# Last stage of an eight-core decoder kernel: biases through TensorE, silu from the bank, new orders

**Trace summary.** The page is one execution under the profiler, slowest core; times in us unless marked ns, Lnnn a source line. Parts: engine busy times, 40 slices in busy tenths (PEclk is TensorE's granted clock), DMA queues, the critical chain, the costliest instruction groups (busy, mean ns, idle before and its releaser), DMA issues.

```text
span 208.8 us, 4218 instructions; the slowest of 8 cores (207.6 to 208.8 us)
## 1 busy us (share of the span) xinstructions
PE 189.8 (91%) x1459; PEld 139.3 (67%) x1468; DVE 148.6 (71%) x392; ACT 124.6 (60%) x305; POOL 63.3 (30%) x91
## 2 busy tenths in 40 slices
PE   8699989999999999799969897999999999988981
PEld 8455554477755689588858797797876645457760
DVE  0098477683486926872777979896698769999983
ACT  2047776687788936415688483645384979870550
POOL 6031373337102003401427524404706270201021
PEclk9999999999999999999999999999999999999999
DMA  3979999960050059500000000000006300000001
GB/s 58 278 179 298 323 314 258 276 181 3 9 191 5 2 143 279 185 0 3 0 0 0 0 3 2 3 0 2 0 3 120 106 3 0 2 5 0 0 3 50
DMA packets 9365, 17.17 MB, mean 82 GB/s; under 512 B 4256, under 2 KB 6560, under 8 KB 8320
## 3 DMA queue, kind: packets, MB, share of 16 engines
q1 hardware_dynamic: 9344, 16.90, 28.6%
HBM read 16.63 MB, written 0.26 MB: 81 GB/s over the span
## 4 chain that ended last, share of the span: by engine, by line
PE 67%; DVE 16%; issue 6%; ACT 4%; DMA 3%; POOL 2%; SPq 0%; POOLq 0%; DVEq 0%; ACTq 0%
PE bank L582 9%; PE bank L575 9%; PE bank L655 6%; PE bank L610 4%; PE bank L541 4%; PE bank L715 4%; PE bank L748 3%; DVE kdiag L1079 3%; DMA w_self<-in_self_qkv 3%; PE bank L600 3%; PE bank L673 2%; PE bank L486 2%; PE bank L555 2%; PE bank L726 2%; PE bank L717 2%
## 5 line engine op out<-in xcount | busy, mean ns | idle before, releaser
L1085 DVE TENSOR_REDUCE row_max<-bank 128x4 f32<-128x512 f32 x48 | 31.7, 682 | 10.9 <-PE bank L575 10.2
L869 ACT ACTIVATE probs<-bank,row_max 128x128 f32<-128x128 f32 x112 | 33.6, 376 | 6.6 <-DVE row_max L1085 5.6
L876 ACT COPY probsT<-bank 128x512 f32<-128x512 f32 x48 | 27.9, 595 | 12.4 <-PE bank L582 10.9
L582 PE MATMUL bank<-ident,probs 128*128 128x128 f32 x192 | 28.7, 279 | 0.3 <-ACT probs L861 0.2
L1425 POOL TENSOR_TENSOR rs<-var,minus_half 128x1 f32<-128x1 f32 x12 | 7.2, 599 | 65.2 <-DVE var L1169 65.2
L582 PEld LDWEIGHTS bank<-ident,probs 128*128 128x128 f32 x192 | 21.4, 142 | 7.8 <-ACT probs L861 3.6
L575 PE MATMUL bank<-kdiag,qkT 64*128 64x512 f32 x80 | 22.6, 641 | 0.1
L465 PE MATMUL bank<-ones 128*128 128x128 f32 x126 | 17.8, 294 | 1.0 <-POOL ones L1356 1.0
L465 PEld LDWEIGHTS bank<-ones 128*128 128x128 f32 x126 | 16.7, 208 | 1.8 <-POOL ones L1356 1.0
L1410 POOL TENSOR_TENSOR kdiag<-qkT,cross_mask 128x512 f32<-128x512 f32 x16 | 16.3, 1042 | 2.0 <-ACT qkT L827 2.0
L1094 DVE TENSOR_TENSOR probs<-bank,row_max 128x512 f32<-128x512 f32 x20 | 13.7, 686 | 1.7 <-PE bank L582 0.8
(11 more groups left out here) (207 smaller groups left out, 395.6 us busy)
## 6 DMA issues: line engine op xcount, KB each, us to landing
raw<-in_lat_o SPq DMA_DIRECT2D x1, 2048.0 KB, 20.1
w_lora_w<-in_lora_w SPq DMA_DIRECT2D x1, 1280.0 KB, 20.2
raw<-in_lat_kv SPq DMA_DIRECT2D x1, 1024.0 KB, 9.1
w_lora_w<-in_lat_q SPq DMA_DIRECT2D x1, 1024.0 KB, 13.3
w_lora_w<-in_lora_w SPq DMA_DIRECT2D x1, 1024.0 KB, 6.1
raw<-in_bit_gate SPq DMA_DIRECT2D x1, 1024.0 KB, 7.7
raw<-in_bit_val SPq DMA_DIRECT2D x1, 1024.0 KB, 10.4
raw<-in_bit_out SPq DMA_DIRECT2D x1, 1024.0 KB, 14.0
```

Of the source, the lines that this page charges most:

```text
L582: mm = pe.transpose(s_bank(ph, s, g)[:, j * T:(j + 1) * T], probs[:, g % 2, j, :], ident[:, :])
L869: nc.scalar.activation(probs[:, g % 2, j, :], s_bank(ph, s, g)[:, j * T:(j + 1) * T], ACT.Exp, bias=row_max[:, slot(ph, s, g), j:j + 1]).t ...
L876: nc.scalar.copy(probsT[:, g % 2, :, :].rearrange("p h t -> p (h t)"), s_bank(ph, s, g)[:, :]).then_inc(sem["pT_sb"], 1)
L1085: V.tensor_reduce(row_max[:, slot(ph, s, g), :], s_bank(ph, s, g)[:, :].rearrange("p (h t) -> p h t", h=HG), AX_X, ALU.max, negate=True).t ...
```

**Starting point.**

| quantity | before |
|---|---|
| three runs | 211.43, 234.64 and 210.58 us, median 211.43 us |
| profiled execution, its own time | 210.67 us |
| its span on the slowest core | 208.8 us (207.6 to 208.8 over the eight) |
| busy, share of the span | PE 91%, DVE 71%, ACT 60%, POOL 30% |
| chain that ended last | PE 67%, DVE 16%, issue 6%, ACT 4%, DMA 3%, POOL 2% |
| granted TensorE clock, per core | 0.994 to 1.000 |

**Computes.**

```python
def bit_linear(x, w, b):
    gamma_x = jnp.clip(jnp.max(jnp.abs(x), axis=-1, keepdims=True), 1e-05, None)
    scale_x = 127.0 / gamma_x
    x_dq = jnp.clip(jnp.round(x * scale_x), -128.0, 127.0) / scale_x
...
    gamma_w = jnp.clip(jnp.mean(jnp.abs(w)), 1e-05, None)
    w_dq = jnp.clip(jnp.round(w / gamma_w), -1.0, 1.0) * gamma_w
...
    return jnp.einsum('bsd,hd->bsh', x_ste, w_ste) + b
gate = jax.nn.silu(bit_linear(x, gate_w, gate_b))
val = bit_linear(x, val_w, val_b)
return bit_linear(gate * val, out_w, out_b)
```

**Modification.** The bias no longer goes through VectorE. GpSimd multiplies the two bias tiles, once for both sequences, by a weight scale (scale_rows). ScalarE makes a diagonal matrix from the identity and the row's quantisation scale (diagonal). TensorE multiplies the two in f32 into each of the four banks (GB) before GV accumulates on top. ScalarE takes silu from the bank with the row scale as its scale, and VectorE's product reads the value bank directly. The steps gate and value of VectorE and the tile of values go. The banks of k are read by silu and by the product, and l's GB waits for these. All four orders are written anew, also for the earlier stages.

```diff
     "PE": (
...
-        "j.PT2 j.PT3 i.y j.S3 j.PV2 j.PT4 j.PO0 j.PT5 j.PV3 j.PT6 j.PV4 j.PV5 j.PT7 j.PV6 k.xqT j.PO1 j.PV7 j.PO2 "
-        "k.GV0 k.GV1 k.GV2 j.oT0 k.warm3 j.y k.GV3 k.warm15 l.xqT k.warm2 l.GV0 l.GV1 l.GV2 l.GV3 k.warm4 k.hT0 "
-        "k.warm9 k.hT1 k.y l.warm5 l.hT0 l.hT1 l.warm1 l.y"),
+        "j.PO2 k.GB2 j.oT0 k.GB0 k.xqT j.y k.GB1 k.GV0 k.GV1 k.GV2 k.GB3 k.GV3 k.warm2 l.GB1 l.GB2 l.xqT l.GB0 "
+        "l.GV0 l.GV1 l.GV2 l.GB3 l.GV3 k.hT0 k.warm3 k.hT1 k.y l.warm5 l.hT0 l.hT1 l.warm1 l.y"),
     "ACT": (
...
+        "j.X12 j.X13 j.PT4 j.PT5 j.X14 j.ov1 j.PT6 j.PT7 k.diag j.ov2 j.oT0 k.xqT k.gate0 k.gate1 l.diag l.xqT "
+        "l.gate0 k.round0 l.gate1 k.round1 k.hT0 k.hT1 l.round0 l.round1 l.hT0 l.hT1"),
     "DVE": (
...
+        "i.xn j.o0 k.quant0 k.quant1 k.quant2 j.rec1 i.ternary7 j.o1 j.rec2 j.o2 k.quant3 i.ternary8 j.y j.stats "
+        "j.aggr j.var j.xn l.quant0 l.quant1 l.quant2 k.hidden0 l.quant3 k.hidden1 k.hscale0 k.hscale1 l.hidden0 "
+        "k.round0 l.hidden1 k.round1 l.hscale0 l.hscale1 k.y k.stats l.round0 k.aggr l.round1 k.var k.xn l.y "
+        "l.stats l.aggr l.var l.xn"),
     "POOL": (
...
+        "h.norm h.Q0 h.Q1 h.vl h.Q2 i.kx h.Q3 g.var i.q i.K0 i.qT i.K1 i.K2 i.K3 j.kx h.var j.qT j.K0 j.q j.K1 "
+        "k.rows0 j.K2 k.rows1 j.K3 i.var k.residual j.var l.residual k.var l.var"),
...
+                def GB(s, r, ph=ph):
+
+                    e, q = r // 2, r % 2
+                    pe.wait_ge(rows_scaled, 2)
+                    pe.wait_ge(sem["r_sb"], ph.at("r_sb", s))
+                    if s == 0:
+                        pe.wait_ge(sem["pT_sb"], cross1.at("pT_sb", NB - 1))
+                    else:
+                        name = "h_ready" if e else "silu"
+                        pe.wait_ge(sem[name], ph.at(name, s - 1, q))
+                    pe.matmul(bank[r][:, :], inv_scale[:, s, :], bit_rows[e][:, q * 512:(q + 1) * 512],
+                              start=True, stop=False)
...
-                                       start=(c == 0), stop=(c == DC - 1))
+                                       start=False, stop=(c == DC - 1))
...
+                def diagonal(s, ph=ph):
+                    act.wait_ge(sem["quant"], ph.at("quant", s, 3))
+                    nc.scalar.activation(inv_scale[:, s, :], ident[:, :], ACT.Copy,
+                                         scale=q1[:, s, 3:4]).then_inc(sem["r_sb"], 1)
...
                 def gate(s, q, ph=ph):
-                    act.wait_ge(sem["gpre"], ph.at("gpre", s, q))
-                    nc.scalar.activation(g_act[s][:, q * 512:(q + 1) * 512], g_pre[s][:, q * 512:(q + 1) * 512],
-                                         ACT.Silu).then_inc(sem["silu"], 1)
+                    act.wait_ge(sem["quant"], ph.at("quant", s, 6))
+                    act.wait_ge(sem["gv_ps"], ph.at("gv_ps", s, q))
+                    nc.scalar.activation(g_act[s][:, q * 512:(q + 1) * 512], bank[q][:, :], ACT.Silu,
+                                         scale=q1[:, s, 4:5]).then_inc(sem["silu"], 1)
...
-                def gate(s, q, ph=ph):
...
-                    V.scalar_tensor_tensor(out=g_pre[s][:, cols], in0=bank[q][:, :], scalar=q1[:, s, 4:5],
-                                           in1=w["bit_bg"][:, cols], op0=ALU.mult, op1=ALU.add).then_inc(sem["gpre"], 1)
...
-                def value(s, q, ph=ph):
...
-                    V.scalar_tensor_tensor(out=val[s][:, cols], in0=bank[2 + q][:, :], scalar=q1[:, s, 5:6],
-                                           in1=w["bit_bv"][:, cols], op0=ALU.mult, op1=ALU.add).then_inc(sem["val"], 1)
...
-                    V.tensor_tensor(hid[s][:, cols], g_act[s][:, cols], val[s][:, cols],
-                                    ALU.mult).then_inc(sem["h_ready"], 1)
+                    V.scalar_tensor_tensor(out=hid[s][:, cols], in0=bank[2 + q][:, :], scalar=q1[:, s, 5:6],
+                                           in1=g_act[s][:, cols], op0=ALU.mult, op1=ALU.mult).then_inc(sem["h_ready"], 1)
...
+                def scale_rows(s, e, ph=ph):
+                    if e == 0:
+                        pool.wait_ge(weights_in[ph.index], weight_count[ph.index])
+                        pool.wait_ge(wsum, 2)
+                    P.tensor_tensor(bit_rows[e], bit_rows[e], gamma[:, 1, e:e + 1].to_broadcast([T, F]),
+                                    ALU.mult).then_inc(rows_scaled, 1)
```

More of the change, by code:

```diff
@@ L87 @@
         "a.warm11 a.xT a.warm3 a.qk a.warm4 a.qkT a.warm4 a.v a.S0 b.xT a.warm2 b.qk a.S1 a.PT0 b.qkT a.PT1 a.PV0 "
[14 rows of a table removed]
-    "ACT": (
[13 rows of a table removed]
-    "DVE": (
[6 rows of a table removed]
-        "e.var f.zT e.xn f.W0 g.down g.norm f.W1 f.D0 g.Q0 g.Q1 f.A f.D1 g.R0 g.Q2 f.y f.stats f.aggr f.var g.Q3 "
[8 rows of a table removed]
-        "l.hscale1 k.y k.stats l.round0 k.aggr l.round1 k.var k.xn l.y l.stats l.aggr l.var l.xn"),
[14 rows of a table added]
+    "ACT": (
[13 rows of a table added]
+    "DVE": (
[6 rows of a table added]
+        "e.var e.xn f.W0 g.down g.norm f.W1 f.D0 g.Q0 g.Q1 f.A f.D1 g.R0 g.Q2 f.zT f.y f.stats f.aggr f.var g.Q3 "
[8 rows of a table added]
+        "l.stats l.aggr l.var l.xn"),
     "POOL": (
[L134 to L137, removed]
+        "a.K0 a.v a.K1 b.K0 c.kx b.K1 c.K0 b.v a.var c.qT c.q c.K1 c.K2 c.K3 d.kx b.var d.q d.K0 d.K1 d.qT d.K2 "
+        "d.K3 c.var e.xT d.var e.D0 e.D1 e.var g.down g.norm g.Q0 f.D0 f.xT f.D1 g.Q1 g.Q2 f.var g.vl g.Q3 h.down "
+        "h.norm h.Q0 h.Q1 h.vl h.Q2 i.kx h.Q3 g.var i.q i.K0 i.qT i.K1 i.K2 i.K3 j.kx h.var j.qT j.K0 j.q j.K1 "
+        "k.rows0 j.K2 k.rows1 j.K3 i.var k.residual j.var l.residual k.var l.var"),
 }
@@ L192, in build_decoder @@
         if ph.kind == "bit":
-            ph.signals(quant=8, xqT_ps=1, xqT_sb=1, gv_ps=4, gpre=2, silu=2, val=2, h_ready=2, hquant=5,
+            ph.signals(quant=8, xqT_ps=1, xqT_sb=1, gv_ps=4, silu=2, h_ready=2, r_sb=1, hquant=5,
                        h_round=2, hq_ready=2, hT_ps=2, hT_sb=2)
@@ L329, in build_decoder @@
         g_act = [kd[s][:, F:2 * F] for s in range(NB)]
-        val = [kd[s][:, 2 * F:3 * F] for s in range(NB)]
         hid = [kd[s][:, 3 * F:4 * F] for s in range(NB)]
@@ L352, in build_decoder @@
         w["bit_bv"] = w_vo[:, 4:8, :].rearrange("p h c -> p (h c)")
+        bit_rows = (w["bit_bg"], w["bit_bv"])
+        inv_scale = sb("inv_scale", [T, NB, T])
         sem = {name: ctx.enter_context(nc.semaphore(name)) for name in totals}
@@ L368, in build_decoder @@
         filled, zeroed = semaphore("filled"), semaphore("zeroed")
+        rows_scaled = semaphore("rows_scaled")
         tables, angles, table_sin = semaphore("tables"), semaphore("angles"), semaphore("table_sin")
@@ L765, in GV @@
                         pe.wait_ge(wsum, WSUM_STEPS)
[L767 to L771, removed]
                     for c in range(DC):
@@ L794, in _ @@
                     "ru": ru, "zT": zT_step, "spread": spread_step, "H": H, "D": Dl, "A": A_step, "Y": Y,
-                    "xqT": xqT_step, "GV": GV, "hT": hT_step}
+                    "xqT": xqT_step, "GB": GB, "GV": GV, "hT": hT_step}
             walk("PE", phases, steps)
@@ L956, in _ @@
                     "wabs": weight_abs, "H": lambda s, q, f=hidden: f(s, 0, q), "D": lambda s, q, f=hidden: f(s, 1, q),
-                    "xqT": xqT_step, "gate": gate, "round": round_step, "hT": hT_step}
+                    "diag": diagonal, "xqT": xqT_step, "gate": gate, "round": round_step, "hT": hT_step}
             walk("ACT", phases, steps)
@@ L1295, in quant, with hidden @@
                                             ALU.mult).then_inc(sem["quant"], 1)
-                def gate(s, q, ph=ph):
+                def hidden(s, q, ph=ph):
                     cols = slice(q * 512, (q + 1) * 512)
                     dve.wait_ge(sem["quant"], ph.at("quant", s))
-                    dve.wait_ge(sem["gv_ps"], ph.at("gv_ps", s, q))
-                    V.scalar_tensor_tensor(out=g_pre[s][:, cols], in0=bank[q][:, :], scalar=q1[:, s, 4:5],
-                                           in1=w["bit_bg"][:, cols], op0=ALU.mult, op1=ALU.add).then_inc(sem["gpre"], 1)
-                def value(s, q, ph=ph):
-                    cols = slice(q * 512, (q + 1) * 512)
-                    dve.wait_ge(sem["gv_ps"], ph.at("gv_ps", s, 2 + q))
-                    V.scalar_tensor_tensor(out=val[s][:, cols], in0=bank[2 + q][:, :], scalar=q1[:, s, 5:6],
-                                           in1=w["bit_bv"][:, cols], op0=ALU.mult, op1=ALU.add).then_inc(sem["val"], 1)
-                def hidden(s, q, ph=ph):
-                    cols = slice(q * 512, (q + 1) * 512)
-                    dve.wait_ge(sem["silu"], ph.at("silu", s, q))
-                    dve.wait_ge(sem["val"], ph.at("val", s, q))
-                    V.tensor_tensor(hid[s][:, cols], g_act[s][:, cols], val[s][:, cols],
-                                    ALU.mult).then_inc(sem["h_ready"], 1)
```

(10 more changed lines are left out.)

**Effect.** Change in run time: -0.52%.

The changed kernel took 210.16 us (median of 20 runs), the kernel before 211.43 us. The ratio is 0.9948 with a 95% interval of 0.9931 to 0.9965: 0.5% faster, some 1.1 us. The ratio is of the fast runs alone, as two of the 20 runs of each kernel fell in a slower state and took over 228 us. The profiled execution shows the same span on the slowest core, 208.8 us, as before, because the start of a core varies more than the change is worth. So the span is cut into stretches that begin after the start. The first ends are the start of the sum z on VectorE (the last step before each normalisation) of units g, j and l; the start of the first stretch is that of unit a's second score matmul, up to which TensorE's order is the same in both kernels.

A forecast was written before the change was run, and what follows sets the result against it. It took TensorE to bound the kernel up to the last stage and VectorE within it. With the last stage even within 0.5 us and 0 to 1 us won by the orders, it gave 210.3 us, range 208.8 to 212.0.

The forecast's parts named there:

- a last stage that comes out even: Last stage: VectorE's queue is replaced by TensorE's, giving back the 2.8 us, so its length stays within 0.5 us.
- Up to the last stage the kernel is bound by TensorE: Stages before the last: TensorE sets the time, busy 32.19 of 33 us in the second cross attention.
- VectorE sets the pace in the last stage: Last stage: after unit l's last GV, bank reads of 1.40 and 1.40 us and products of 1.28 us precede the row maximum.
- VectorE's bank reads of unit l go, 2.8 us: Last stage: without the two reads, VectorE alone would reach the row maximum up to 2.8 us earlier.
- TensorE's eight f32 matmuls: Last stage: eight GB of 512 columns at 0.9 to 1.0 us each are added to TensorE's queue.
- the six f32 matmuls behind j's output matmuls: TensorE after j.y: six GB of 0.95 us, 5.7 us, within 9.8 us of work up to l's last GV.
- GpSimd's two tiles: GpSimd's two added tiles of 1024 columns cost about 2 us each and fit into its idle time.
- The new orders of the earlier stages: Stages before the last: the new orders win only TensorE's small gaps, an estimated 0 to 1 us.
- The strongest way to the other side: Last stage: GB2 of l waits for k's product, holding l's transpose; TensorE ends 1.5 us later, for 212.5 us.

**Why the prediction was right, and where it failed.**

The prediction said 210.3 us, even within 2%; the time was 210.16 us, 0.5% faster. That the two agree within 0.14 us is in part luck. Its terms were a last stage that comes out even, within 0.5 us, and 0 to 1 us from the orders; their middle is 0.5 us, so 210.9 us, and nothing in it adds up to the 1.1 us that 210.3 stands for. Below, the sum of a unit is the start of VectorE's addition z, the last step before that unit's normalisation.

The main cause of the 0.5%: not the lighter arithmetic as such. The last stage from j's sum to l's sum is 16.41 us before and 16.42 us after. The 1.12 us come from the orders ahead of it, 0.48 us from the first stages and 0.65 us between the sums of units g and j (45.56 us before, 44.91 now). With the old arithmetic in the same late orders, units g to j took 44.71 us, even shorter than in the change, but the last stage 19.52 us. With the old arithmetic and the new orders only up to the middle of unit j, units g to j took 45.92 us, longer than before. So the second part comes from the places of the steps, and what the new arithmetic does is to let k's matmuls and VectorE's steps stand behind j's sum without making the end later. Only this one way to put k's old steps behind j's sum was tried, and the old arithmetic with the late rounding step alone was not; so it stays open how much of the 0.65 us the old arithmetic could have had.

Step by step:

- "Up to the last stage the kernel is bound by TensorE": true of the busy time, but not at every unit's sum. The changed kernel with one rounding step of VectorE (1.23 us) put back ahead of i's sum took 0.62 us more from h's sum to i's, and that sum then waited 0.65 us for VectorE with its product ready. That VectorE sets the pace in the last stage: so in the trace of before, where VectorE was busy 6.62 of 7 us. The bank reads of unit l did not follow its last matmul, though: they began at 194.21 us, while its matmuls ran from 193.41 to 195.08, and it was VectorE's own queue that placed them.
- VectorE's bank reads of unit l go, 2.8 us, and TensorE's eight f32 matmuls give them back, so the last stage comes out even: right. The forecast had one such matmul at 0.9 to 1.0 us, and it took 0.90; l's last matmul was to end near 197.5 us, and ended at 197.55; the row maximum was to start at 198.6 to 199 us, and started at 198.70. Two errors cancel in the time of l's last matmul: the six f32 matmuls behind j's output matmuls took 5.4 us and not 5.7, and TensorE stood still for 0.43 us ahead of unit l's, waiting for the diagonal, which the sum did not have. That this is what happened, and not that either cost nothing, was shown by leaving the eight matmuls out: j's sum to l's sum then took 15.18 us and the kernel 0.9867 of before. The 2.8 us were an upper bound, of which 1.23 us would have been had.
- GpSimd's two tiles cost about 2 us each and fit into its idle time: 1.89 us each, and true of the changed kernel. With the old orders ahead it was not: they met VectorE's 2048-column step, which took 1.80 us in place of 1.28, and the last stage's change with the old orders up to the middle of unit j came out at a ratio of 1.0007.
- "The new orders of the earlier stages can win only TensorE's small gaps, an estimated 0 to 1 us": this step failed. The sum is 1.12 us, a little outside, but the reasoning is what was wrong. It looked for gaps on the busiest engine and left out that the diff moves work across j's sum. Before, three GV of unit k (1.24 us of matmuls) stood between j's last transposes and its oT, and the silu of k on ScalarE ahead of the copy of oT. After, one GB stands in each of the two waits of TensorE there, and GV and silu have gone behind. The timeline of the kernel before, with o_sb (VectorE), oT's copy and j's y:

```profile
184.46 0.41 DVE L1144 TENSOR_TENSOR o_sb<-bank,rec 128x96 f32<-128x96 f32 x2
...
185.43 0.38 PE L633 MATMUL bank<-ident,o_sb 128*128 128x128 f32 x2
...
185.62 0.63 ACT L938 ACTIVATE kdiag<-kdiag 128x512 f32<-128x512 f32 x1 [0.40 <-DVE kdiag L1301]
...
186.16 0.35 ACT L889 COPY oT<-bank 128x256 f32<-128x256 f32 x1
...
186.56 1.13 PE L655 MATMUL bank<-w_cross_o,oT 128*128 128x256 f32 x4
```

and of the changed one:

```profile
185.05 0.23 DVE L1159 TENSOR_TENSOR o_sb<-bank,rec 128x64 f32<-128x64 f32 x1
...
185.40 0.38 PE L635 MATMUL bank<-ident,o_sb 128*128 128x128 f32 x2
...
185.82 0.37 ACT L898 COPY oT<-bank 128x256 f32<-128x256 f32 x1 [1.50 <-PE bank L635]
```

  From the end of o_sb to the start of y it is 1.69 us before (184.87 to 186.56) and 1.31 us after (185.28 to 186.59): 0.38 of the 0.48 us between the sums of i and j. Before, the copy of oT began 0.73 us after the start of its transposes, behind a silu of 0.63 us; now it begins 0.42 us after it. The other piece is a rounding step of 1.16 to 1.23 us on VectorE that has left its place ahead of i's sum: moved back alone, units g to j took 45.26 us in place of 44.91. Read as steps from one kernel to the next, the 0.65 us are three: the new orders up to the middle of unit j lose 0.36 us by themselves (45.56 to 45.92), the changed last stage with its orders from the middle of j on gives 0.66 (to 45.26), and the late rounding step 0.35 (to 44.91). Another sequence of steps could size them otherwise. What exactly in the first stages gives the 0.48 us was not tried apart; that the orders of the first two stages do it was, with 0.44 us.
- The strongest way to the other side, l's transposes held behind GB: they were held. The quantised x was ready at 192.41 us and its transposes began at 193.78 us. The time shows no cost, and the trace no gap of TensorE behind them. The size given to it does not add up either: 1.5 us on top of 210.3 is 211.8 us and not 212.5.

**What to carry to other kernels.**

Moving work from the engine that leads a stage to its neighbour wins only until the neighbour's queue is as long: add up both queues from the same event, with dummy matmuls taken out, before counting the relief. In a kernel with written orders, ask of a diff not only what each stage costs but which steps cross the sum that the next unit waits for; here lighter work behind that sum won nothing behind it, and made room there for steps whose leaving won 0.65 us ahead of it. When a gain is half a per cent, compare stretches between fixed events core by core: they agreed within 0.03 us where spans of the cores differed by 2.

**What the runs showed of the hardware.**

TensorE's clock held through a gap on some cores and not on others in the same execution. With the eight GB left out, TensorE had 2.6 us without work ahead of l's transposes; on one core the eight GV instructions behind the gap took 3.59 us, on another 1.90 us. Windows of the first of them (stretch, busy us by engine, PEclk):

```profile
188.00:190.00 2.00, 0.00 (x0) 0.00 (x0) 1.86 (x8) 0.82 (x2) 0.61 (x1) 0.98 0.00 0
190.00:194.00 4.00, 3.40 (x10) 1.17 (x10) 2.77 (x10) 2.24 (x5) 0.00 (x0) 0.50 0.00 0
```

and of the second:

```profile
188.00:190.00 2.00, 0.00 (x0) 0.00 (x1) 1.86 (x9) 0.68 (x2) 0.47 (x1) 1.00 0.00 0
190.00:194.00 4.00, 2.34 (x13) 0.98 (x14) 3.60 (x11) 2.45 (x5) 0.00 (x0) 1.00 0.00 0
```

0.50 is the lower of the two levels, 1.2 GHz, and 1.00 the higher, 2.4 GHz. The first core's stretch from j's sum to l's was 16.68 us in place of 15.18. In the changed kernel GB fill that gap, and the granted clock was 1.00 from 183 to 195 us. On three other cores of the kernel without GB the clock fell earlier, with waits of 0.38, 0.63 and 0.35 us standing on TensorE within 3 us ahead of j's y: from 184 to 188 us it was 0.57 and 0.58 on two of them, y took 2.07 to 2.08 us in place of 1.13, and g to j 45.52 us in place of 44.59. The other five cores had the same waits and kept the clock there.

The table load of ScalarE ahead of the first silu, 1.28 us, moved onto a waiting path in the change, where before it ran at 183.94 us while ScalarE had nothing else to do:

```profile
189.04 1.28 ACT L953 ACT_TABLE_LOAD   x1 [1.88 <-PE bank L782]
190.34 1.27 ACT L953 ACTIVATE kdiag<-bank,q 128x512 f32<-128x512 f32 x2
191.50 0.40 ACT L942 ACTIVATE inv_scale<-ident,q 128x128 f32<-128x128 f32 x1
```

The diagonal of unit l (191.50 us) stands behind load and silu, though VectorE had the row scale that it reads ready at 191.16 us, and TensorE waits 0.43 us for it. So an earlier load could give up to some 0.3 us in the last stage, an estimate from these rows; it was not tried.
